# The engines' orders set for a softmax done one head ahead, three heads begun in the last projection group, and an out projection in sixteen turns

## The chip, the cores and the metric

One Trainium2 chip, one NeuronCore. The metric is the device time of one execution in microseconds. Engines: PE (TensorE), DVE (VectorE), ACT (ScalarE), POOL (GpSimd), SP (SyncE, which issues nearly all of the DMAs here).

## What is computed

A gated block: cross-attention with 32 heads of 128 on 8 sequences of 128 tokens (512 channels), then a feed-forward layer with eight low-rank experts of which the two best are weighed in. All is float32.

```python
h = layernorm(x); hn = rmsnorm(h) * ln_weight
q, k, v = hn @ w_q.T, ctx @ w_k.T, ctx @ w_v.T           # 8 x 128 x (32 heads x 128)
score = einsum('bqhd,bkhd->bhqk', q, k) + position_bias  # masked with -inf
attn = einsum('bhqk,bkhd->bqhd', softmax(score), v)
x = x + tanh(g_xattn) * (h + attn @ w_out.T)
y = layernorm(x)
r = y @ W_base.T + b_base; top2 = top_k(softmax(y @ W_gate.T), 2)   # weights renormalised
x = x + tanh(g_ffn) * (r + sum_over_experts(((y @ A_e.T) * route_e) @ B_e.T))
```

## The kernel before

The program writes each engine's order out by hand and orders engines by semaphores; an engine runs its instructions strictly in that order, a DMA queue too.

**Accuracy.** A float32 product is made of three fp32r matmuls: each operand is split in a rounded part (`_hi`, ACT copies into an fp32r tile) and a rest (`_lo`, DVE or POOL subtract), and hi x hi, hi x lo and lo x hi are added in PSUM (`three`). Scores, values and transposes are done in plain float32 (two records each).

**Projection, 12 groups.** Groups 0 to 3 make v, 4 to 7 k, 8 to 11 q, eight heads each, and store them to DRAM scratch (`v_scr`, `k_scr`, `q_scr`). A group is one 2x2 block product done in seven products instead of eight (P1, P2, P5, P6, P7, P4, P3 in PE's order), each for four places (PSUM banks `chain[t]` and `extra[t]`) with 2 x 3 matmuls of 512 columns: 168 matmuls a group. The four weight blocks A11, A12, A21, A22 of a group are loaded by SP (`reload_w`). POOL makes their sums (`sum_p5`, `sum_p7`, `sum_p6`, `sum_p3`, in that order with `make_lo` of P1, P2 and P4), ACT rounds (`next_hi(g, i)` makes the rounded weights of step i for group g + 1), DVE takes the other rests (`next_lo`). Between the products ACT keeps partial sums (`keep_p1` after P1, `keep_u2` after P6, `keep_u3` after P7) and makes the block c21 after P4; DVE makes c11 (after P2, from kept_p1), c22 (from kept_u3 and P5) and c12 (after P3). PE's P5 at a place waits for c11 there, P6 for `p1_kept`, P7 for `u2_kept`, P4 for `u3_kept`, P3 for c22; the next group's P2 waits for c12. SP stores the blocks from a ring of six buffers for DVE and two for ACT. In group 7 the right-hand operand changes from the context to the normalised x, so its sums and forms (`token_sum`, `make_t_hi`, `make_t_lo`) are made anew. In groups 4 to 7 PE also turns two tiles of x each (eight transposes a group).

**Into the heads.** The last group runs its places in two halves, (0, 1) and then (2, 3). Heads 0 and 1 have their loads in `load_first` and their scores made by PE inside the second half. K and Q of head 2, its position bias and K and Q of head 3 are issued by SP after the last stores, then `acc` (x as the running sum, 2 MB), which DVE scales in `begin_sum`: four tiles behind head 0, four behind head 1.

**Heads.** Iteration h of PE: scores of head h + 2 for sequences 0 to 3 (half 0), the out tiles `before`, `attend(h, 0)`, scores of half 1, the out tiles `after` with the eight transposes of head h + 1's probabilities put between their matmuls, `attend(h, 1)`. For each half of the scores: DVE adds the full bias (mask and position, made by POOL in one buffer, `add_bias`) into `probs`, takes the negated maximum; ACT does four exps with their sums (`exp_scores`); DVE makes the scale factors (`prob_scales`: a reciprocal and a 128x4 product); POOL multiplies (`scale_probs`); PE transposes; ACT copies (`copy_probsT`); PE attends with v; ACT rounds the result (`attn_rounded`), DVE takes the rest (`attn_rest`).

**Out projection.** Heads are taken together in turns (`TURNS`); while the heads of turn n run, the eight token tiles of turn n - 1 are put out, 3 x (heads of the turn) matmuls a tile, into one of two banks (`out_bank`), and DVE adds each into `acc` (`add_out`); PE's tile m waits until tile m - 2 is added. `tiles_at(h)` deals the tiles over the heads of the running turn: four a head in a turn of two, two a head in a turn of four. The last turn's tiles are put out in the feed-forward part. ACT and POOL split the head's 128x512 piece of w_out (`piece_hi`, `piece_lo`).

In DVE's iteration before the change, both halves' factors of head h + 1 stand first, then half 0 of head h + 2 (bias, maximum), adds, the rest of (h, 0), half 1 of h + 2, adds, the rest of (h, 1).

## Time and profile before

| | us |
|---|---|
| runs shown: median (lowest to highest) | 909.78 (909.44 to 911.39) |
| the profiled execution | 909.38 |
| its span, first to last instruction | 907.6 |
| mean granted clock of TensorE | 0.977 |
| PE / DVE / ACT / POOL busy | 851.3 / 481.0 / 422.5 / 417.6 |

The span runs from group 0 (to 48.6 us) through eleven further groups (to 489), the heads (to 849) and the feed-forward part. PE's busy time is modelled, since matmuls are pipelined: the spacing of the matmuls' starts tells more than their durations. The clock has two levels, 2.4 and 1.2 GHz; a granted share below 1 is a mean over a stretch.

### The profile page before, as it was taken

To read this page: it belongs to the slowest core of one execution; us is meant where nothing else is said; L and a number is where in the kernel's file an instruction comes from. 1 tells how busy PE (TensorE), PEld (TensorE's weight loads), DVE (VectorE), ACT (ScalarE), POOL (GpSimd) and SP (SyncE) were. 2 spreads that over 40 slices of the span, in tenths; PEclk is the share of its full clock that TensorE was granted. 3 is DMA by queue.
4 is the path that set the end of the run, shared out by engine and by line. 5 is a ranking of instruction groups with operands and counts; after the bars stand their busy time and mean duration, and the time that the engine had idled before them with its cause. 6 is when DMAs were issued, how large, how long until landed. Compare 5 with 4: busy or idle time off the path is not lost.

```text
span 907.6 us, 12552 instructions
## 1 busy us (share of the span) xinstructions
PE 851.3 (94%) x4338; PEld 711.2 (78%) x4338; DVE 481.0 (53%) x794; ACT 422.5 (47%) x1043; POOL 417.6 (46%) x301
## 2 busy tenths in 40 slices
PE   8979999999999899999996788799999999989997
PEld 6768888888888778888885767678888888878886
DVE  6864444434424763432432575666556655565664
ACT  5534444444545354344433545555555555554332
POOL 0274537245361715435131455555555555454365
PEclk9999999999999989999998789999999999999999
DMA  5455663646446163534485737555555555351001
GB/s 208 163 177 193 232 206 131 221 140 209 175 139 219 56 222 135 197 132 147 157 266 186 265 132 229 169 170 177 192 181 171 168 176 185 127 175 59 12 36 59
DMA packets 93135, 149.62 MB, mean 165 GB/s; under 512 B 7312, under 2 KB 44304, under 8 KB 93072
## 3 DMA queue, kind: packets, MB, share of 16 engines
q1 hardware_dynamic: 93072, 148.81, 48.6%
q8 instruction: 35, 0.57, 0.3%
q14 instruction: 28, 0.23, 0.1%
HBM read 96.36 MB, written 52.43 MB: 164 GB/s over the span
## 4 chain that ended last, share of the span: by engine, by line
PE 56%; DVE 16%; ACT 15%; issue 8%; DMA 2%; POOL 2%; SPq 0%; ACTq 0%; DVEq 0%; POOLq 0%
PE chain L1231 9%; PE chain L1232 9%; PE chain L1233 9%; ACT probs L736 8%; PE extra L1231 8%; PE extra L1233 7%; PE extra L1232 7%; DVE probs L1058 4%; DVE neg_max L1065 4%; ACT attn_hi L761 3%; ACT probsT L754 3%; DVE attn_lo L1082 2%; PE extra L1369 1%; PE extra L1372 1%; PE extra L1375 1%
## 5 line engine op out<-in xcount | busy, mean ns | idle before, releaser
L510 POOL TENSOR_TENSOR w_lo<-w_raw,w_hi 128x1024 fp32r<-128x1024 f32 x33 | 81.9, 2483 | 211.7 <-ACT w_hi L629 211.7
L736 ACT ACTIVATE probs<-probs,neg_max 128x128 f32<-128x128 f32 x256 | 99.7, 391 | 165.9 <-DVE neg_max L1065 165.9
L1369 PE MATMUL extra<-wo_hi,attn_hi 128*128 128x512 f32 x240 | 105.6, 440 | 6.2 <-DVE acc L1091 4.8
L1082 DVE TENSOR_TENSOR attn_lo<-chain,attn_hi 128x512 fp32r<-128x512 f32 x64 | 44.3, 692 | 121.4 <-ACT attn_hi L761 121.4
L1231 PE MATMUL chain<-t_hi,w_hi 128*128 128x512 f32 x256 | 101.2, 395 | 3.4 <-ACT kept_p L667 3.4
L1372 PE MATMUL extra<-wo_lo,attn_hi 128*128 128x512 f32 x240 | 102.4, 427 | 0.0
L1375 PE MATMUL extra<-wo_hi,attn_lo 128*128 128x512 f32 x240 | 101.8, 424 | 0.0
L1233 PE MATMUL chain<-t_hi,w_lo 128*128 128x512 f32 x256 | 100.6, 393 | 0.0
L1232 PE MATMUL chain<-t_lo,w_hi 128*128 128x512 f32 x256 | 100.6, 393 | 0.0
L538 POOL TENSOR_TENSOR full_bias<-mask_bias,pos_bias 128x1024 f32<-128x1024 f32 x32 | 76.5, 2392 | 51.9 <-DMA pos_bias<-in_bias 42.0
L629 ACT ACTIVATE w_hi<-w_raw 128x1024 fp32r<-128x1024 f32 x59 | 62.3, 1057 | 81.5 <-PE extra L1233 66.1
L547 POOL TENSOR_TENSOR probs<-probs,prob_scale 128x512 f32<-128x512 f32 x64 | 66.5, 1040 | 65.8 <-DVE prob_scale L1075 62.5
L554 POOL TENSOR_TENSOR wo_lo<-wo_raw,wo_hi 128x512 fp32r<-128x512 f32 x32 | 40.9, 1277 | 96.6 <-ACT wo_hi L748 96.6
L1342 PE MATMUL extra<-ident,probs 128*128 128x128 f32 x256 | 68.5, 286 | 15.7 <-POOL probs L547 15.7
L859 DVE TENSOR_TENSOR w_lo<-w_sum,w_hi 128x1024 fp32r<-128x1024 f32 x24 | 38.2, 1590 | 84.2 <-ACT w_hi L629 84.1
L1355 PEld LDWEIGHTS chain<-probsT,v 128*128 128x128 f32 x512 | 68.0, 196 | 14.0 <-ACT probsT L754 9.7
L1330 PE MATMUL chain<-kT,qT 128*128 128x128 f32 x512 | 71.2, 285 | 7.2 <-DMA qT<-q_scr 7.2
L1355 PE MATMUL chain<-probsT,v 128*128 128x128 f32 x512 | 69.8, 280 | 8.2 <-ACT probsT L754 8.2
L1231 PE MATMUL extra<-t_hi,w_hi 128*128 128x512 f32 x192 | 74.9, 390 | 0.0
L1233 PE MATMUL extra<-t_hi,w_lo 128*128 128x512 f32 x192 | 74.7, 389 | 0.0
L1232 PE MATMUL extra<-t_lo,w_hi 128*128 128x512 f32 x192 | 74.7, 389 | 0.0
L1330 PEld LDWEIGHTS chain<-kT,qT 128*128 128x128 f32 x512 | 65.9, 202 | 7.7 <-DMA qT<-q_scr 7.7
(154 smaller groups left out, 1866.4 us busy)
## 6 DMA issues: line engine op xcount, KB each, us to landing
...
```

The costliest lines, as they stand in the source:

```text
L510: pool.tensor_tensor(w_lo[i][:, :], w_from[i][:, :], w_hi[i][:, :].bitcast(F32), ALU.subtract).then_inc(w_lo_made[i], 1)
L538: pool.tensor_tensor(full_bias[:, :, :], mask_bias[:, :, :], pos_bias[p][:, :].unsqueeze(1).broadcast_to([P, B, P]), ALU.add).then_inc(bia ...
L736: ins = act.activation(probs[p][:, b, :], probs[p][:, b, :], ACT.Exp, bias=neg_max[:, p, b:b + 1], scale=1.0, accum_out=sums[:, p, b:b + 1])
L1231: pe.matmul(to, lh, rh, start=start, stop=False, skip_group_check=True)
L1232: pe.matmul(to, lh, rl, start=False, stop=False, skip_group_check=True)
L1233: return pe.matmul(to, ll, rh, start=False, stop=stop, skip_group_check=True)
L1330: ins = pe.matmul(score[half][:, (b % HALF) * P:(b % HALF + 1) * P], qT[p][:, at], kT[p][:, at], start=True, stop=True)
L1342: ins = pe.transpose(turned[half][:, (b % HALF) * P:(b % HALF + 1) * P], probs[h % 2][:, b, :], ident[:, :])
L1355: ins = pe.matmul(attended[half][:, (b % HALF) * P:(b % HALF + 1) * P], v[h % 3][:, b, :], probsT[h % 2][:, b, :], start=True, stop=True)
L1369: pe.matmul(bank, ah[:, at], wh, start=first, stop=False, skip_group_check=True)
L1372: pe.matmul(bank, ah[:, at], wl, start=False, stop=False, skip_group_check=True)
L1375: ins = pe.matmul(bank, al[:, at], wh, start=False, stop=final, skip_group_check=True)
```

## The change

- `TURNS` becomes sixteen turns of two heads; `MOST` stays 4 (the size of the buffers).
- Start: the two halves of the first token block are loaded from ACT's DMA queue instead of SP's, and P1 of group 0 takes its first half of the channels for all four places before the second.
- Groups: `next_hi` of P6 on ACT and `next_lo` of P6 on DVE move behind keep_u3 and c22. In group 0, P2's rounding moves behind P5's and P7's; in group 1, those of P6, P4 and P3 and their rests move behind keep_p1 and c11.
- Last group: SP loads bias, K, Q (heads 2 and 3) and v of head 2 between the last stores. PE makes the scores of head 2 before P3; DVE, ACT and POOL take head 1's softmax to its end and head 2's as well.
- Heads: DVE's factors and POOL's scaling of head h + 2 are done in iteration h, half by half, instead of those of head h + 1; `add_bias(h + 3)` stands between POOL's two scalings; `attn_rounded` and `attn_rest` of (h, 1) move to iteration h + 1, ACT's copies are parted, and the bias loads come one head earlier.

```diff
@@ -46,12 +46,12 @@
-TURNS = (2, 2, 4, 4, 4, 4, 4, 4, 2, 2)
+TURNS = (2,) * (H // 2)
 TURN_OF = [n for n, size in enumerate(TURNS) for _ in range(size)]
 FIRST_OF = [sum(TURNS[:n]) for n in range(len(TURNS))]
 LAST_TURN = len(TURNS) - 1
 LAST = H - 1
-MOST = max(TURNS)
+MOST = 4
@@ -291,7 +291,6 @@
                 at = slice(c * BANK, (c + 1) * BANK)
                 sp.dma_start(w_raw[A11][:, at], w_v[0, A11, :, at]).then_inc(first_w_loaded[c], 16)
-                sp.dma_start(t_raw[B11][:, c, :], ctx[B11, :, c, :]).then_inc(first_t_loaded[c], 16)
             load_w(0, A12)
             load_t(B21)
@@ -422,8 +421,15 @@
                     elif g + 2 < GROUPS:
                         reload_w(g + 2, A11)
+                    if g == GROUPS - 1 and places[0] == 2:
+                        load_bias(2)
+                        load_kq(2)
                     for t in places:
                         store_c22(g, t)
+                    if g == GROUPS - 1 and places[0] == 2:
+                        load_bias(3)
+                        load_kq(3)
+                        load_v(2)
                     if g == 0:
                         reload_w(1, A22)
@@ -438,20 +444,17 @@
                         reload_w(2, A21)
-            load_kq(2)
-            load_bias(2)
-            load_kq(3)
             sp.dma_start(acc[:, :, :], x.rearrange("b p d -> p b d")).then_inc(acc_loaded, 16)
             next_piece = 2
             for h in range(H):
-                if h + 2 < H:
+                if 0 < h and h + 2 < H:
                     load_v(h + 2)
                 while next_piece < len(split) and next_piece <= pieces_at(h)[-1] + 1:
                     load_piece(next_piece)
                     next_piece += 1
-                if h + 3 < H:
-                    load_bias(h + 3)
+                if h + 4 < H:
+                    load_bias(h + 4)
                 if h == 4:
                     wait_stored(GROUPS - 1)
@@ -539,14 +542,13 @@
                                    ALU.add).then_inc(bias_made, 1)
-            def scale_probs(h):
+            def scale_probs(h, half):
                 p = h % 2
-                for half in range(2):
-                    a, b = HALF * half, HALF * (half + 1)
-                    pool.wait_ge(scale_made, 2 * h + half + 1)
-                    pool.tensor_tensor(probs[p][:, a:b, :], probs[p][:, a:b, :],
-                                       prob_scale[:, p, a:b].unsqueeze(2).broadcast_to([P, HALF, P]),
-                                       ALU.mult).then_inc(probs_scaled, 1)
+                a, b = HALF * half, HALF * (half + 1)
+                pool.wait_ge(scale_made, 2 * h + half + 1)
+                pool.tensor_tensor(probs[p][:, a:b, :], probs[p][:, a:b, :],
+                                   prob_scale[:, p, a:b].unsqueeze(2).broadcast_to([P, HALF, P]),
+                                   ALU.mult).then_inc(probs_scaled, 1)
             def piece_lo(n):
@@ -555,14 +557,22 @@
             add_bias(0)
             add_bias(1)
-            scale_probs(0)
+            scale_probs(0, 0)
+            scale_probs(0, 1)
+            add_bias(2)
+            scale_probs(1, 0)
+            scale_probs(1, 1)
+            add_bias(3)
+            scale_probs(2, 0)
+            scale_probs(2, 1)
             for h in range(H):
-                if h + 2 < H:
-                    add_bias(h + 2)
-                if h + 1 < H:
-                    scale_probs(h + 1)
                 for n in pieces_at(h):
                     piece_lo(n)
+                if h + 2 < H and h > 0:
+                    scale_probs(h + 2, 0)
+                    if h + 3 < H:
+                        add_bias(h + 3)
+                    scale_probs(h + 2, 1)
             pool.wait_ge(base_bias_loaded, 16)
@@ -688,6 +698,8 @@
                     make_t_hi(0, i)
+            for c in range(2):
+                act.dma_start(t_raw[B11][:, c, :], ctx[B11, :, c, :]).then_inc(first_t_loaded[c], 16)
             first_hi(0)
             first_hi(1)
@@ -704,26 +716,27 @@
             for t in range(PLACES):
                 make_c21(0, t)
-            for i in (S_P2, S_P5, S_P7):
+            for i in (S_P5, S_P7, S_P2):
                 next_hi(0, i)
             for g in range(1, GROUPS - 1):
-                if g == 1:
-                    next_hi(0, S_P6)
-                    next_hi(0, S_P4)
-                next_hi(g - 1, S_P3)
+                if g > 1:
+                    next_hi(g - 1, S_P3)
                 for t in range(PLACES):
                     keep_p1(g, t)
...
                         copy_x(2 * (g - V_GROUPS))
                         copy_x(2 * (g - V_GROUPS) + 1)
+                if g == 1:
+                    for i in (S_P6, S_P4, S_P3):
+                        next_hi(0, i)
                 next_hi(g, S_P1)
                 next_hi(g, S_P2)
...
                 for t in range(PLACES):
                     keep_u2(g, t)
-                next_hi(g, S_P6)
                 for t in range(PLACES):
                     keep_u3(g, t)
+                next_hi(g, S_P6)
                 next_hi(g, S_P7)
                 for t in range(PLACES):
@@ -783,25 +796,30 @@
                 keep_u3(g, t)
             exp_scores(1, 0)
+            exp_scores(1, 1)
             for t in (2, 3):
                 make_c21(g, t)
-            exp_scores(1, 1)
+            exp_scores(2, 0)
+            exp_scores(2, 1)
             for h in range(H):
-                if h + 2 < H:
-                    exp_scores(h + 2, 0)
-                attn_rounded(h, 0)
+                if h > 0:
+                    attn_rounded(h - 1, 1)
                 if h == H // 2:
...
                 for n in pieces_at(h):
                     piece_hi(n)
-                if h + 2 < H:
+                if 0 < h and h + 2 < H:
+                    exp_scores(h + 2, 0)
+                attn_rounded(h, 0)
+                if h + 1 < H:
+                    copy_probsT(h + 1, 0)
+                if 0 < h and h + 2 < H:
                     exp_scores(h + 2, 1)
                 if h + 1 < H:
-                    copy_probsT(h + 1, 0)
                     copy_probsT(h + 1, 1)
-                attn_rounded(h, 1)
+            attn_rounded(LAST, 1)
             def make_y(t):
@@ -1018,14 +1036,17 @@
                 if g == 1:
                     next_lo(0, S_P7)
-                    next_lo(0, S_P6)
-                next_lo(g - 1, S_P4)
-                next_lo(g - 1, S_P3)
+                else:
+                    next_lo(g - 1, S_P4)
+                    next_lo(g - 1, S_P3)
                 if g == 3:
                     dve.wait_ge(x_moments_made, B)
...
                 for t in range(PLACES):
                     make_c11(g, t)
+                if g == 1:
+                    for i in (S_P6, S_P4, S_P3):
+                        next_lo(0, i)
                 ln_stage(g)
                 next_lo(g, S_P1)
@@ -1034,9 +1055,9 @@
                     sum_last_token(1)
                 next_lo(g, S_P5)
-                next_lo(g, S_P6)
                 for t in range(PLACES):
                     make_c22(g, t)
+                next_lo(g, S_P6)
                 next_lo(g, S_P7)
                 if 3 <= g < 7:
@@ -1065,15 +1086,14 @@
                                   negate=True).then_inc(max_made, 1)
-            def prob_scales(h):
+            def prob_scales(h, half):
                 p = h % 2
-                for half in range(2):
-                    a, b = HALF * half, HALF * (half + 1)
-                    dve.wait_ge(exp_made, 2 * h + half + 1)
-                    dve.reciprocal(sums_inv[:, p, a:b], sums[:, p, a:b]).then_inc(sums_inverted, 1)
-                    dve.wait_ge(sums_inverted, 2 * h + half + 1)
-                    dve.tensor_tensor(prob_scale[:, p, a:b], sums_inv[:, p, a:b], row_scale[:, a:b],
-                                      ALU.mult).then_inc(scale_made, 1)
+                a, b = HALF * half, HALF * (half + 1)
+                dve.wait_ge(exp_made, 2 * h + half + 1)
+                dve.reciprocal(sums_inv[:, p, a:b], sums[:, p, a:b]).then_inc(sums_inverted, 1)
+                dve.wait_ge(sums_inverted, 2 * h + half + 1)
+                dve.tensor_tensor(prob_scale[:, p, a:b], sums_inv[:, p, a:b], row_scale[:, a:b],
+                                  ALU.mult).then_inc(scale_made, 1)
             def attn_rest(h, half):
@@ -1115,31 +1135,41 @@
             for t in (2, 3):
                 make_c11(g, t)
-            prob_scales(0)
+            prob_scales(0, 0)
+            prob_scales(0, 1)
             bias_and_max(1)
             for t in (2, 3):
                 make_c22(g, t)
+            prob_scales(1, 0)
+            prob_scales(1, 1)
+            bias_and_max(2)
             for t in (2, 3):
                 make_c12(g, t)
+            prob_scales(2, 0)
+            prob_scales(2, 1)
             for h in range(H):
                 before, after = tiles_at(h)
-                if h + 1 < H:
-                    prob_scales(h + 1)
-                if h + 2 < H:
+                ahead = 0 < h and h + 2 < H
+                if ahead:
                     add_scores_bias(h + 2, 0)
                     take_max(h + 2, 0)
+                if h > 0:
+                    attn_rest(h - 1, 1)
                 for n, t in before:
                     add_out(n, t)
+                if ahead:
+                    prob_scales(h + 2, 0)
                 attn_rest(h, 0)
-                if h + 2 < H:
+                if ahead:
                     add_scores_bias(h + 2, 1)
                     take_max(h + 2, 1)
+                    prob_scales(h + 2, 1)
                 for n, t in after:
                     add_out(n, t)
-                attn_rest(h, 1)
                 if h < TURNS[0]:
                     for t in range(HALF * h, HALF * (h + 1)):
                         begin_sum(t)
+            attn_rest(LAST, 1)
             def make_x1(t):
@@ -1245,11 +1275,18 @@
                 return ((w_hi[i][:, own], w_lo[i][:, own]), (t_hi[i][:, c, :], t_lo[i][:, c, :]))
+            def first_products():
+
+                for c in range(2):
+                    pe.wait_ge(first_w_lo, c + 1)
+                    pe.wait_ge(first_t_lo, c + 1)
+                    for t in range(PLACES):
+                        ins = three(chain[t][:, :], *operands(0, S_P1, t, c), start=c == 0, stop=c == 1)
+                        if c == 1:
+                            ins.then_inc(products, 1)
+
             def product(g, i, t, to, start):
                 for c in range(2):
-                    if g == 0 and i == S_P1 and t == 0:
-                        pe.wait_ge(first_w_lo, c + 1)
-                        pe.wait_ge(first_t_lo, c + 1)
                     ins = three(to, *operands(g, i, t, c), start=start and c == 0, stop=c == 1)
                 ins.then_inc(products, 1)
@@ -1263,17 +1300,18 @@
             def forms_made(g, i):
-                if not (g == 0 and i == S_P1):
-                    pe.wait_ge(w_lo_made[i], g + 1)
+                pe.wait_ge(w_lo_made[i], g + 1)
                 if (g == 0 and i != S_P1) or g == X_FIRST:
                     n = 0 if g == 0 else 1
...
             def do_p1(g, places):
+                if g == 0:
+                    first_products()
+                    return
                 forms_made(g, S_P1)
                 for t in places:
-                    if g > 0:
-                        pe.wait_ge(c21_made, placed(g - 1, t))
+                    pe.wait_ge(c21_made, placed(g - 1, t))
                     product(g, S_P1, t, chain[t][:, :], True)
                     if t == 1 and V_GROUPS <= g < X_FIRST:
@@ -1404,15 +1442,18 @@
                     do_p7(g, places)
                     do_p4(g, places)
+                    if beside:
+                        make_scores(2, 0)
+                        make_scores(2, 1)
                     do_p3(g, places)
             for h in range(H):
                 before, after = tiles_at(h)
-                if h + 2 < H:
+                if 0 < h and h + 2 < H:
                     make_scores(h + 2, 0)
                 for n, t in before:
                     put_out_next(n, t)
                 attend(h, 0)
-                if h + 2 < H:
+                if 0 < h and h + 2 < H:
                     make_scores(h + 2, 1)
                 todo = [(h + 1, b) for b in range(B)] if h + 1 < H else []
```

## Rows read from the trace of the kernel before

**Rows 1.** The page: the span, and busy time, share and instructions of PE.

```profile
span 907.6 us, 12552 instructions
PE 851.3 (94%) x4338; PEld 711.2 (78%) x4338; DVE 481.0 (53%) x794; ACT 422.5 (47%) x1043; POOL 417.6 (46%) x301
```

**Rows 2.** Stretches: from:to us, length, busy by engine (instructions), granted clock, DMA, GB/s.

```profile
48.56:93.63 45.07, 39.98 (x170) 32.31 (x168) 27.55 (x30) 20.27 (x28) 25.76 (x10) 0.96 0.50 169
93.63:131.71 38.08, 38.08 (x170) 31.53 (x169) 18.71 (x24) 16.60 (x24) 19.10 (x8) 1.00 0.64 217
286.73:331.95 45.22, 41.77 (x177) 34.16 (x176) 28.90 (x25) 23.39 (x37) 19.35 (x7) 0.92 0.42 147
...
488.69:533.75 45.06, 28.75 (x146) 25.04 (x145) 21.67 (x42) 16.73 (x62) 19.35 (x13) 0.70 0.69 232
533.75:595.12 61.37, 52.32 (x339) 44.99 (x337) 38.63 (x73) 31.97 (x116) 30.89 (x23) 0.97 0.61 196
595.12:789.53 194.41, 184.92 (x1154) 157.71 (x1153) 116.97 (x217) 103.83 (x379) 102.88 (x73) 1.00 0.52 171
789.53:849.22 59.69, 57.09 (x330) 48.71 (x329) 35.66 (x59) 26.77 (x86) 29.93 (x23) 1.00 0.34 105
```

**Rows 3.** Chain that ended last, heads 29 and 30: start us, us, what.

```profile
826.63 0.23 PE extra L1369
...
829.61 0.23 PE extra L1369
...
833.03 0.89 PE chain L1355 x8
...
841.31 0.89 PE chain L1355 x8
```

**Rows 4.** The same chain, heads 12 to 26, first and last of a repeated link.

```profile
632.95 0.87 issue
...
784.15 0.87 issue
```

**Rows 5.** Groups by line, 600 to 780 us: busy, mean ns, idle before and releaser.

```profile
L736 ACT ACTIVATE probs<-probs,neg_max 128x128 f32<-128x128 f32 x133 | 51.8, 391 | 85.9 <-DVE neg_max L1065 85.9
L538 POOL TENSOR_TENSOR full_bias<-mask_bias,pos_bias 128x1024 f32<-128x1024 f32 x17 | 40.9, 2407 | 0.0
...
L1082 DVE TENSOR_TENSOR attn_lo<-chain,attn_hi 128x512 fp32r<-128x512 f32 x34 | 23.5, 692 | 70.8 <-ACT attn_hi L761 70.8
...
L761 ACT ACTIVATE attn_hi<-chain 128x512 fp32r<-128x512 f32 x33 | 19.1, 579 | 0.0
```

**Rows 6.** Timeline of DVE: start us, us, what.

```profile
643.68 1.01 DVE L1075 TENSOR_TENSOR prob_scale<-sums_inv,row_scale 128x4 f32<-128x4 f32 x1
...
794.60 1.34 DVE L1075 TENSOR_TENSOR prob_scale<-sums_inv,row_scale 128x4 f32<-128x4 f32 x1
```

**Rows 7.** Timelines of SP and PE at 490, and acc's load (KB, us to landing).

```profile
490.20 0.43 SPq L359 DMA_DIRECT2D kT<-k_scr  x1
...
496.31 2.08 PE L1330 MATMUL chain<-kT,qT 128*128 128x128 f32 x8 [7.24 <-DMA qT<-q_scr]
...
acc<-in_x SPq DMA_DIRECT2D x1, 2048.0 KB, 11.9
```

**Rows 8.** Chain that ended last, second group.

```profile
45.60 3.77 DMA w_raw<-in_w_v
...
60.82 1.05 ACT kept_p L655 x2
...
65.70 0.43 PE extra L1232
```

**Rows 9.** Timelines of ACT and PE, eighth group; in brackets the wait before.

```profile
315.80 1.06 ACT L629 ACTIVATE w_hi<-w_sum 128x1024 fp32r<-128x1024 f32 x1 [5.35 <-POOL w_sum L498]
...
318.44 0.77 PE L1231 MATMUL chain<-t_hi,w_hi 128*128 128x512 f32 x1 [3.45 <-ACT kept_p L667]
```

**Rows 10.** Timeline of PE at the start.

```profile
8.64 0.47 PE L1231 MATMUL chain<-w_hi,t_hi 128*128 128x512 f32 x1 [1.44 <-DVE t_lo L854]
```

## The prediction

> **What bounds the kernel now.** The page first [rows 1]: PE is busy 94% of 907.6 us. No step is taken off PE and none is given to it, so the change can only win back time in which PE stands or runs at its lower clock. To size that, I cut the span where PE changes from one piece of work to the next [rows 2]. A group of the projection without loss takes 38.08 us (93.63 to 131.71, the third); the second takes 45.07 and the eighth 45.22, in which eight transposes of x are due as well (0.9 us by the price below). So 7.0 and 6.2 us are lost there.
>
> For the heads I price PE's work by the spacing in the chain where nothing waits, in head 29 [rows 3]: 15 matmuls of 512 columns from 829.61 to 833.03, 0.228 us each; nine of them with eight transposes between from 826.63 to 829.61, so (2.98 - 9 x 0.228) / 8 = 0.116 for a transpose; 0.89 for half a head's scores or values. A head with 24 out matmuls is 24 x 0.228 + 4 x 0.89 + 8 x 0.116 = 9.96 us, one without out matmuls 4.49. Against that the stretches of rows 2 read:
> - 488.69 to 533.75 (the projection's last matmul, heads 0 to 2): 0.23 + 2 x 4.49 + 9.96 = 19.2 of work in 45.06, 25.9 lost.
> - 533.75 to 595.12 (heads 3 to 8; heads 4 to 7 have 12 out matmuls, since the turn before them is short): 2 x 9.96 + 4 x 7.22 = 48.8 in 61.37, 12.6 lost.
> - 595.12 to 789.53 (heads 9 to 26): 18 x 9.96 = 179.3 in 194.41, 15.1 lost.
> - 789.53 to 849.22 (head 27, heads 28 and 29 with 48 out matmuls each, heads 30 and 31 without scores): 9.96 + 2 x 15.43 + 8.18 + 7.25 = 56.3 in 59.69, 3.4 lost.
>
> **What waits in the heads.** The chain repeats the same link every 10.80 us: (784.15 - 632.95) / 14 [rows 4]. It isn't PE's: it is a ring of DVE and ACT, the maximum of the next half, its four exps, ACT's copies that stand behind them in order, the rounding rest, then the next half. ACT waits 85.9 us for maxima over 17 heads, 5.1 per head, and DVE 70.8 us for ACT's rounding, 4.2 per head [rows 5]. Since the ring sets the pace, the 12-matmul heads also take 10.8, and the matmuls missing there are paid again in heads 28 and 29.
>
> **The change, part by part, in this profile's clock.**
>
> *Heads in the steady state.* Let 0 be PE's start on scores(h+2, 0). Unhindered, PE has scores 0 to 0.89, two out tiles of six matmuls to 3.61, attend to 4.51, scores to 5.40, a tile with six transposes to 7.46, one with two to 9.06, attend to 9.96. Durations for the rest are those of rows 5 (0.69 for each of DVE's operations on 512 elements, of which one that waits for nothing starts 0.61 after the last); a result is read some 0.18 us after the next matmul's start. DVE: bias 1.07, maximum 1.79 to 2.48, rest of (h-1, 1), both waiting adds until 4.6; scale factors 4.6 (exps end at 4.15). ACT rounds the attended half at 4.7, DVE takes its rest 5.3 to 6.0, bias to 6.6, maximum to 7.3. ACT copies the transposes at 6.95 to 7.45, does four exps to 9.0; DVE has its factors at 9.4 and the last two adds by 10.6. The next bias is due at 11.0: DVE has 0.4 us to spare. PE's next tile needs the first of those adds (10.0) at 10.82. POOL's full bias, due at 11.0, is made 6.65 to 9.05, its scaling by 10.5, needed at 15.3. Without PE the ring is 0.72 + 0.70 + 1.83 + 0.36 + 0.61 + 0.72 + 0.70 + 1.65 + 0.36 + 1.22 = 8.9 us. So PE becomes the bound, at 9.96.
> The 16 turns of two add 48 adds on DVE (15 x 8 against 9 x 8 in the loop), 48 x 0.61 to 0.68 = 29 to 33 us; two more per head fit in the 4.2 us that DVE waits in each [rows 5]. If that cover were gone, each would cost its 0.6. PE's matmul count stays. Every head from 2 to 29 has 24 out matmuls, so the 12.6, 15.1 and 3.4 go: 31.1 us gained. Head 30 of the kernel before has the new shape, four tiles of six: from 833.92 to 842.20 [rows 3] it takes 8.28, for 8.18 of work.
>
> *Port.* The small product of a half's factors (128x4) lasts 1.01 us beside POOL's scaling of the other half at 643.68, and 1.34 at 794.60 [rows 6], where DVE's other operations keep their 0.69. In the new order POOL's 2.40 us full bias starts as DVE ends its second bias, and the product comes 2.45 us later: 0.05 us behind its end. I take 0 and keep 0 to 0.3 per head (28 x 0.3 = 8 us).
> The Trainium skill (SBUF - State Buffer, Who interferes with whom) says that a DVE instruction with two SBUF inputs and a GpSimd instruction that reads SBUF exclude each other for a whole instruction, and that whichever issues first goes first. By this rule, which the 1.01 agrees with, the new place of the full bias is the danger of this change, and the last rival below is what it would make of it.
>
> *The way into the heads.* The last half group ends on PE at 489; with scores(2) ahead of P3 it ends at 490.7. Now PE waits 7.24 us there for K and Q of head 2, whose loads SP issues at 490.20 behind the last stores [rows 7]. In the new order these stand behind store_c11, at 473.8; bias 3, K and Q 3 and v(2) follow store_c22 at 485.5, and what they wait for (bias_made 2 at 473.6, scores of head 1 at 480.9) is past, so the two late c21 stores behind them aren't held. Head 1's factors, head 2's bias and maxima are taken on DVE 485.8 to 490.5; c12 slips by 2 us to 491.8, with SP's stores. ACT's c21 slips by 1.2 us behind exp(1, 1): read next by attend(0, .) at 490.7. PE then has heads 0 and 1 up to 497.1 without a wait.
> What is late next is acc. Its load (2 MB, 11.9 us to landing [rows 7], behind 2 MB of K and Q) is issued at 492.2, with some 1.5 MB ahead of it: it lands near 500; I keep 497 to 504.5. DVE reaches begin_sum at 494.2, not 508 as now, and in order stands until 500.2; behind it queue bias and maximum of head 3 and attn_rest(0, 1), for which PE's attend(1, 1) waits from 497.1 to 504.3, 7 us, after which PE is at half clock for some matmuls, as after other waits of this kernel (0.43 apart [rows 8]). Then out tile 3 waits for DVE's second begin_sum until 514.8, and head 4 starts at 529.5. From 488.0 to 529.5 there are 2.7 (P3) + 2.7 + 4.5 + 2 x 9.96 = 29.8 us of work, so 11.7 are lost in place of 25.9: 14.2 gained (7 to 19 by the landing).
>
> *Second group.* Its chain [rows 8]: A12, issued at 45.60 behind the stores of c21, lands at 49.37, the roundings that ACT has queued behind A12 follow, P5 is rounded at 50.35, DVE's c12 comes at 53.93; then ACT rounds P6, P4 and P3 before it keeps p1 at 60.82, so PE waits for c11 until 64.94, and then has 0.43 between matmuls for some 3 us. With P5 ahead of P2 on ACT, it is rounded at 45.7; DVE's subtraction waits for POOL until 48.2 and ends at 49.35, c12 follows, and P2 starts at 54.0 instead of 54.76. With keep_p1 ahead of P6, c11 is there at 55.5 and P5 starts at 59.5 unhindered. P6 and P3 are rounded by 59.6, needed from 64.9. Gain 6.5 of 7.0 (4 to 7, since the loads of group 2 keep their own waits).
>
> *Eighth group.* PE waits 3.45 us for keep_u3 at 318.44 [rows 9]: ACT stands 5.35 us on P6's sum, which POOL makes behind the token sums, and keep_u3 is behind that; then twelve matmuls at 0.43. With keep_u3 and c22 ahead of P6 both are ready before PE asks (311; 316 for 320); P6's forms come at 318, needed at 342. Gain 6.2 (5 to 6.3). In the other groups P6's forms come one step later, needed four steps on: 0.
>
> *Start.* The two first token loads go to ACT's queue, and all four places take the first half before the second. PE's 12 matmuls of 2.7 us fill its 1.44 us wait at 8.64 [rows 10]. But P5 waits for DVE's string of 1.2 us operations that begins with P2's forms, whose weights move little: 0.9 (0 to 1.8). ACT's two issues (0.43 each on SP [rows 7]) are done before the first weights land: 0.
> The Trainium skill (DMA: Bandwidth & Descriptors, Issuing engines are not separate DMA queues) holds that issuing from two engines saves the issue time alone, since all transfers run on the same 16 DMA engines. By it the earlier issue gives next to nothing, and the gain is 0 to 0.5 less; no row shows two rings at once.
>
> **Sum.** 0.9 + 6.5 + 6.2 + 14.2 + 31.1 = 58.9. The profiled execution took 909.38, its span 907.6, so 1.8 lie outside; the median of the runs shown is 909.78. 909.4 - 58.9 = **850.5 us**.
>
> **Rivals.** (a) The steps hold: 850.5 (843 to 857), 0.6. (b) DVE's spare 0.4 us is too small and the period is set by DVE and ACT at about 10.35, half way between 9.96 and 10.80: 28 x 0.4 = 11, 862; for it, the tie of ACT's copy and the second maximum at 7.4; 0.15. (c) The ring is only turned round and stays at 10.80: 28 x 0.84 = 24, 874; against it, the factors no longer stand between the rest and the next bias; 0.07. (d) acc lands by 497, and the way in costs 7 us less: 843 or below; 0.1. (e) The new roundings in groups 1 and 8 only move the wait: +9, 859; 0.05. (f) Slower: POOL's full bias and a scaling (2.40 + 1.04) come in front of DVE's second product in every head, the last two adds stand behind it and PE's next tile waits for them. That ring (scores 0.89, bias, maximum, exps, factors, add, two tiles, attend) is 8.9 us without it, so it decides from 3.1 us of waiting per head (12.0, where 850.5 + 28 x 2.1 reaches 909); with 3.4 it gives 850.5 + 28 x 2.4 = 917. Nothing in the rows makes POOL start late enough; 0.02. No change: 0.01.
>
> The range must leave out no more than 2 in 10: from 841, the lower half of (d), to 866, which takes in (b) and (e). (f) and (c), no change and the rest of (d) are left out: 0.15. This kernel can be told from no change from about 0.2%: faster 0.97, same 0.01, slower 0.02.
>
> **What would show it.** A span of 9.9 to 10.0 us per head from head 4 on, with no ACT or DVE in the chain there; groups 2 and 8 at about 38.5 and 39; one half-clock stretch, near 500 less what was gained before, with PE waiting for attn_lo or for probsT and DVE for acc. I am wrong if the chain between heads is still exps and maxima, if PE waits for the adds, or if begin_sum isn't what DVE stands on.

## The result and the profile after

The changed kernel takes 866.6 us (864.6 to 868.6) where the kernel before takes 909.6 (909.4 to 911.4) beside it: a ratio of 0.952 [0.950, 0.955]. 850.5 was forecast, 841 to 866 as the range: the direction holds, the gain is 43 us in place of 59, and the time lies just outside. The profiled execution took 868.60, the longest of the four runs shown, so some of what it loses is its own. The page of the changed kernel, span, engines and chain; where before PE was 94% busy [rows 1], it is 96%, and PE makes up 86% of the chain:

```profile
span 866.8 us, 12696 instructions
...
PE 835.6 (96%) x4338; PEld 704.8 (81%) x4338; DVE 488.5 (56%) x842; ACT 428.1 (49%) x1043; POOL 419.6 (48%) x301
...
PE 86%; DVE 5%; DMA 4%; ACT 2%; issue 2%; POOL 1%; SPq 0%; DVEq 0%; ACTq 0%; POOLq 0%
```

The stretches that answer to [rows 2], cut at the same places of PE's work (from:to us, length, busy by engine, granted clock, DMA share, GB/s):

```profile
49.67:90.06 40.39, 38.36 (x170) 31.45 (x169) 26.11 (x30) 17.80 (x25) 26.47 (x10) 1.00 0.55 185
...
283.16:322.13 38.97, 38.97 (x177) 32.36 (x176) 28.86 (x25) 22.94 (x37) 17.09 (x7) 1.00 0.41 142
480.67:517.55 36.88, 22.34 (x130) 19.71 (x129) 20.31 (x39) 15.42 (x56) 16.87 (x12) 0.77 0.71 246
517.55:577.61 60.06, 60.06 (x387) 52.63 (x386) 41.47 (x84) 35.87 (x126) 33.97 (x24) 1.00 0.61 200
577.61:757.85 180.24, 180.24 (x1155) 157.81 (x1154) 125.92 (x250) 105.93 (x371) 103.09 (x73) 1.00 0.58 192
757.85:808.42 50.57, 46.25 (x282) 39.72 (x281) 30.85 (x58) 26.34 (x84) 26.83 (x20) 1.00 0.30 99
```

| stretch | before | after | gained | forecast |
|---|---|---|---|---|
| up to the second group | 48.56 | 49.67 | -1.1 | 0.9 |
| second group | 45.07 | 40.39 | 4.7 | 6.5 |
| eighth group | 45.22 | 38.97 | 6.2 | 6.2 |
| last matmul of P3, heads 0 to 2 | 45.06 | 36.88 + 1.78 (scores of head 2, now ahead of P3) | 6.4 | 14.2 |
| heads 3 to 31 | 315.47 | 290.87 | 24.6 | 31.1 |
| sum | | | 40.8 | 58.9 |

The span fell by just these 40.8 (907.6 to 866.8). Of the 58.9 forecast, 18.1 are missing: 2.0 at the start, 1.8 in the second group, 7.8 in the way into the heads, 6.5 in the heads. A head from 3 to 26 takes (60.06 + 180.24) / 24 = 10.01 us, so 24 x 0.05 = 1.2 of the 6.5 lie there; the rest is at the end. PE's waits from 40 to 810 us name the places (us in total, times, longest):

```profile
PE chain L1393 <- DVE attn_lo L1102: 11.3, 1, 11.3
PE extra L1407 <- DVE acc L1111: 7.6, 3, 3.3
PE chain L1261 <- ACT kept_u L671: 2.0, 1, 2.0
```

**The way in.** Timelines of DVE and PE in the changed kernel (start us, us, what; in brackets the wait before):

```profile
494.57 1.92 DVE L1122 TENSOR_SCALAR acc<-acc,x_factor,x_shift 128x512 f32<-128x512 f32 x4 [10.33 <-DMA acc<-in_x]
...
504.03 3.60 DVE L1122 TENSOR_SCALAR acc<-acc,x_factor,x_shift 128x512 f32<-128x512 f32 x4
```

```profile
498.56 2.04 PE L1393 MATMUL chain<-probsT,v 128*128 128x128 f32 x8 [11.27 <-DVE attn_lo L1102]
...
510.20 0.79 PE L1407 MATMUL extra<-wo_hi,attn_hi 128*128 128x512 f32 x1 [3.27 <-DVE acc L1111]
```

DVE stands 10.33 us on acc with `attn_rest(0, 1)` behind it in order, PE stands on that, and later on the first adds behind the second batch. That batch takes 3.60 us where the first took 1.92; on POOL a scaling and a piece's rest run beside it:

```profile
504.19 1.28 POOL L549 TENSOR_TENSOR probs<-probs,prob_scale 128x512 f32<-128x512 f32 x1 [0.36 <-DVE prob_scale L1095]
505.44 1.45 POOL L556 TENSOR_TENSOR wo_lo<-wo_raw,wo_hi 128x512 fp32r<-128x512 f32 x1
```

Three experiments below leave this part as it is (`e3_piece_behind`, `e4_u2_first`, `e6_after_old_turns`). In their profiles the stretch of 36.88 us takes 33.9 to 34.3, and the wait of 11.27 takes 9.7 to 9.8; in a fourth (`e2_start_sp`) the stretch takes 37.4. So some 3 us of this stretch change from one execution to the next.

**The end of the heads.** Heads 27 and 29 take 11.86 and 13.15 us. Heads 26 to 30 have a second piece to round (W_base and w_b), which ACT has ahead of `exp(h + 2, 0)`. The longest pieces of the chain there (start us, us, what):

```profile
748.60 4.43 DMA wo_raw<-in_w_base
...
753.59 1.63 ACT probs L749 x8
...
769.90 0.53 SPq L365
770.47 5.51 DMA wo_raw<-in_w_base
...
776.55 1.63 ACT probs L749 x8
...
782.71 0.70 DVE acc L1111
```

SP issues that load only behind v of head h + 2, whose place comes free when head h - 1 is attended; the load takes 4.4 to 5.5 us, the exps stand behind it on ACT, and the adds behind the late exps' factors on DVE.

**Second group.** ACT rounds P2 of the next group when A12 lands, and `keep_u2`, for which PE's P7 waits 2.0 us, stands behind that (timeline of ACT):

```profile
70.98 1.06 ACT L639 ACTIVATE w_hi<-w_raw 128x1024 fp32r<-128x1024 f32 x1 [8.30 <-DMA w_raw<-in_w_v]
...
72.89 2.04 ACT L671 ACTIVATE kept_u<-chain 128x512 f32<-128x512 f32 x4
```

### The profile page after: what moved, and what is told of

Read it like the earlier page. It is cut to its first block, busy times and chain, and to the rows that moved or that the text cites. A ratio compares the mean times of both kernels' runs of the same rounds, so it can differ in the third digit from the quotient of the medians.

```text
span 866.8 us, 12696 instructions
## 1 busy us (share of the span) xinstructions
PE 835.6 (96%) x4338; PEld 704.8 (81%) x4338; DVE 488.5 (56%) x842; ACT 428.1 (49%) x1043; POOL 419.6 (48%) x301
## 4 chain that ended last, share of the span: by engine, by line
PE 86%; DVE 5%; DMA 4%; ACT 2%; issue 2%; POOL 1%; SPq 0%; DVEq 0%; ACTq 0%; POOLq 0%
PE chain L1261 10%; PE chain L1262 10%; PE chain L1263 10%; PE extra L1261 8%; PE extra L1262 8%; PE extra L1263 8%; PE extra L1407 6%; PE extra L1413 6%; PE extra L1410 6%; PE chain L1393 6%; PE chain L1368 5%; PE extra L1380 3%; DMA acc<-in_x 1%; ACT probs L749 1%; DMA wo_raw<-in_w_base 1%
## 5 line engine op out<-in xcount | busy, mean ns | idle before, releaser
L1111 DVE TENSOR_TENSOR acc<-extra,acc 128x512 f32<-128x512 f32 x120 | 80.1, 687 | 8.7 <-PE extra L1413 8.3
L1393 PE MATMUL chain<-probsT,v 128*128 128x128 f32 x512 | 68.3, 277 | 11.3 <-DVE attn_lo L1102 11.3
L935 DVE TENSOR_TENSOR dve_out<-extra,kept_p 128x512 f32<-128x512 f32 x48 | 33.1, 691 | 63.8 <-PE extra L1263 63.8
L941 DVE TENSOR_TENSOR dve_out<-kept_p,extra 128x512 f32<-128x512 f32 x48 | 32.3, 686 | 64.1 <-ACT kept_p L677 61.3
L1368 PE MATMUL chain<-kT,qT 128*128 128x128 f32 x512 | 68.0, 277 | 0.0
L1368 PEld LDWEIGHTS chain<-kT,qT 128*128 128x128 f32 x512 | 63.1, 194 | 0.2
```

Source lines behind the costliest of these rows:

```text
L1111: dve.tensor_tensor(acc[:, t, :], out_bank[t % 2][:, :], acc[:, t, :], ALU.add).then_inc(out_added, 1)
L1368: ins = pe.matmul(score[half][:, (b % HALF) * P:(b % HALF + 1) * P], qT[p][:, at], kT[p][:, at], start=True, stop=True)
L1393: ins = pe.matmul(attended[half][:, (b % HALF) * P:(b % HALF + 1) * P], v[h % 3][:, b, :], probsT[h % 2][:, b, :], start=True, stop=True)
```

## The experiments

Each starts from the changed kernel, unless it says otherwise; times are medians.

### The way into the heads: DVE's order, acc's landing, both

`e1_sum_at_add`:

```diff
                 for n, t in before:
+                    if n == 0:
+                        begin_sum(t)
                     add_out(n, t)
...
                 for n, t in after:
+                    if n == 0:
+                        begin_sum(t)
                     add_out(n, t)
-                if h < TURNS[0]:
-                    for t in range(HALF * h, HALF * (h + 1)):
-                        begin_sum(t)
```

> The changed kernel, with DVE's eight begin_sums (the first step of the sum on acc) no longer in two batches at the ends of heads 0 and 1, but each just ahead of the add_out that needs it. The theory: the way into the heads loses 19.6 us because DVE stands on acc's load (landing 494.5) with attn_rest(0, 1) behind it in order, and then because the second batch (3.60 us for four) stands in front of the adds. Then PE should go through head 1 in about 4.6 us, wait only at the third out tile until acc is there and one begin_sum and one add are done (about 496), and lose 5 to 7 us in heads 1 and 2 together: 13 us off (10 to 16), about 853.5 for 866.6. Rival one: acc's landing itself sets the way in, whatever DVE does meanwhile; then 0 to 4 off. Rival two: eight more operations of 0.5 to 0.9 us between bias, maxima and adds in heads 2 and 3 make DVE the bound there; heads 2 and 3 then last 12 to 13 us and about 8 come off.

857.75 us, 0.943 [0.941, 0.946]: 8.9 off, where 10 to 16 were expected. From P3's last matmul to the end of head 4 it takes 48.66 us in place of 56.90. PE goes through head 1 as expected, and then comes a wait that neither theory had (timeline of PE):

```profile
493.71 2.08 PE L1369 MATMUL chain<-kT,qT 128*128 128x128 f32 x8 [8.00 <-DMA qT<-q_scr]
```

K and Q of head 4 are queued behind acc's 2 MB. So DVE's standing cost 8 us between these two profiles (5 to 6 against `e3_piece_behind` and `e4_u2_first`, where the stretch takes 54.3 and 53.9), and under it lay a second limit, the transfers. The second rival came true in small: head 4 takes 11.2 to 11.3 us in the four profiles with begin_sums between the adds and sixteen turns (here, `e7_acc_early`, `e9_all`, `e10_all_warm`), with a wait of PE of 0.9 to 1.0 for an add, where the changed kernel has 10.0.

`e12_acc_only` changes the landing alone: acc in quarters, each loaded when the projection's buffers under it are free.

```diff
+            def load_acc(a):
+                sp.dma_start(acc[:, a:a + 2, :],
+                             x[a:a + 2, :, :].rearrange("b p d -> p b d")).then_inc(acc_loaded[a // 2], 16)
                         load_kq(2)
+                        load_acc(0)
+                        load_acc(4)
...
                         load_kq(3)
+                        load_acc(2)
                         load_v(2)
...
-            sp.dma_start(acc[:, :, :], x.rearrange("b p d -> p b d")).then_inc(acc_loaded, 16)
...
                     load_kq(h + 4)
+                if h == 0:
+                    load_acc(6)
```

> The changed kernel with acc in four quarters as in the run with early quarters, but with the begin_sums where the change has them, in two batches of four at the ends of heads 0 and 1: the landing alone, to set beside the place of the begin_sums alone (857.75) and both together (856.57). The theory: two things lay on top of each other in the way in, DVE standing on acc and K and Q of head 4 standing behind acc's 2 MB. With tiles 0 to 3 there when DVE comes to the first batch, attend(1, 1) waits no longer; PE waits 3 to 4 us for K and Q of head 4, and the second batch, which needs tiles 6 and 7 (behind K and Q 4, landing near 492), holds the adds of head 2 by 2 to 4 us. Loss of the way in 7 to 9 us in place of 19.6: about 856 (854 to 859). This is also the price of the forecast's rival (d), in which an earlier acc was to bring 7 us. The rival: the begin_sums in batches cost the same wherever acc lands (DVE reaches the adds late by itself): 862 or more.

856.7 us (855.2 to 864.3), 0.944 [0.939, 0.949]; the stretch takes 46.27 us. The loss of the way in is 9 us (46.27 less 37.3 of work by the forecast's prices: 0.23, 2.7 for head 0, 4.5 for head 1, 3 x 9.96; 19.6 in the changed kernel), as expected, but the waits aren't those expected: `attend(1, 1)` still waits 3.0 us, since the first batch takes 4.10 us beside POOL; then the first add comes 1.94 late (timeline of PE):

```profile
488.10 2.04 PE L1401 MATMUL chain<-probsT,v 128*128 128x128 f32 x8 [3.04 <-DVE attn_lo L1110]
...
499.75 0.50 PE L1415 MATMUL extra<-wo_hi,attn_hi 128*128 128x512 f32 x1 [1.94 <-DVE acc L1119]
```

`e7_acc_early` has both edits.

> The changed kernel, with the begin_sums just ahead of their adds as in the run before this set, and acc loaded in four quarters: tiles 0, 1, 4 and 5 (1 MB) behind K and Q of head 2, where the DMA engines are idle for some 10 us; tiles 2 and 3 behind K and Q of head 3; tiles 6 and 7 behind K and Q of head 4. The theory: with the begin_sums out of the way, the way in is bound by the transfers: K and Q of head 4 land at 493.7 because 2 MB of acc are in front of them at some 0.39 MB per us, and PE waits 8.0 us for them. With 1.5 MB less ahead of them they land 3.8 us earlier, PE waits 3 to 4.5 us, and 4 to 5 us come off against 857.75: about 853.5 (851 to 855). Rival: the transfers are not the bound but SP's order with its waits; K and Q 4 are issued no earlier, and 0 to 1 us come off.

856.6 us, 0.940 [0.938, 0.942]. In the stretch the theory holds: 43.87 us, 4.8 less than with the place alone, and PE's wait for K and Q of head 4 is 3.3. On the clock only 1.2 show, and the 851 to 855 expected are missed: in its profile the first group's P5 starts 1.6 us later and heads 27 to 29 take 1.9 us more than in `e1_sum_at_add`, both parts that the edit doesn't touch. The three medians, 857.8, 856.7 and 856.6, don't show that both edits together are worth more than the landing alone.

### The end of the heads, and what the turns bring

`e3_piece_behind`:

```diff
-                for n in pieces_at(h):
-                    piece_hi(n)
+                piece_hi(pieces_at(h)[0])
...
                     copy_probsT(h + 1, 1)
+                for n in pieces_at(h)[1:]:
+                    piece_hi(n)
```

(and POOL's `piece_lo` likewise, behind `scale_probs(h + 2, 1)`).

> The changed kernel, with the rounding of the extra pieces (W_base and w_b, heads 26 to 30) moved on ACT from ahead of exp(h + 2, 0) to the end of the head, and its rest on POOL behind both scalings. The theory: heads 27 and 29 last 11.86 and 13.15 us in place of 10.01 because ACT stands in order on the load of the extra piece with the exps behind it. Then every head from 3 to 29 lasts 10.0, and 5 us come off (4 to 5.3): about 861.6. Rival one: the load only comes late because SP's queue is held; the wait moves to the next head's own piece, and 0 to 2 come off. Rival two: the later rests of the pieces hold up the first product with W_base behind the heads; then the tail is longer by what the heads gain.

859.2 us, 0.945 [0.942, 0.947]. Heads 27 to 29 take 30.26 us in place of 35.02, and the tail behind the heads is no longer than before (58.3 us for 58.4). The row of these three heads:

```profile
753.08:783.34 30.26, 30.21 (x194) 26.28 (x193) 21.31 (x44) 19.73 (x68) 18.76 (x15) 1.00 0.48 147
```

So 4.8 us hung on the place of the extra pieces in ACT's and POOL's order, as expected. The span is 9.6 shorter; the rest, 2.1 at the start and 2.6 in heads 1 and 2, lies where the edit changes nothing.

`e5_before_turns` is the kernel before with the new turns alone:

```diff
-TURNS = (2, 2, 4, 4, 4, 4, 4, 4, 2, 2)
+TURNS = (2,) * (H // 2)
```

> The kernel before, with the sixteen turns of two heads alone; every order of the engines as before. The theory: the ring of DVE and ACT sets 10.80 us per head whatever PE has to do, so heads 4 to 7 keep their 10.8 with 24 out matmuls in place of 12, and heads 28 and 29 fall from 15.4 to 10.8, while the two more adds per head fit in the time that DVE waits: 9 us off (7 to 10), about 901, and the chain of the heads still DVE and ACT. Rival one: the turns are what makes PE the bound; then heads last 10.0 and 30 us come off, 879. Rival two: the two more adds per head stand in the ring, 0.6 us each over 26 heads; then nothing comes off or the kernel is up to 20 us slower.

906.5 us, 0.992 [0.990, 0.995]: 5 off. Its stretches, heads 9 to 26 and 27 to 31:

```profile
600.35:794.76 194.41, 185.00 (x1154) 159.19 (x1153) 138.53 (x253) 103.94 (x381) 102.61 (x73) 1.00 0.52 172
794.76:847.50 52.74, 46.53 (x283) 39.79 (x281) 36.14 (x59) 25.33 (x81) 27.71 (x21) 1.00 0.38 118
```

194.41 to the hundredth, 10.80 a head: the ring keeps its pace with two more adds in each, and turns alone don't make PE the bound. Against [rows 2], heads 27 to 31 gain 7.0, not 9: heads 27 to 29 take 12.0 each. ACT doesn't wait for the extra piece's load there, but SP, which has one more piece to issue, stands until that piece's buffer is free, with the bias load behind it. So POOL's full bias starts late, and DVE's first product of factors, 0.16 us in a steady head, runs beside it and ends with it (timelines of POOL and DVE):

```profile
796.50 2.39 POOL L538 TENSOR_TENSOR full_bias<-mask_bias,pos_bias 128x1024 f32<-128x1024 f32 x1 [1.79 <-DMA pos_bias<-in_bias]
```

```profile
797.59 1.32 DVE L1075 TENSOR_TENSOR prob_scale<-sums_inv,row_scale 128x4 f32<-128x4 f32 x1
```

It takes 1.32, 1.54 and 1.33 us in the three heads, which is the 1.2 us that they are over the ring. Heads 3 to 8 take 63.60 and give 2.2 back, so those with 12 matmuls had not all been at 10.8.

`e6_after_old_turns` is the changed kernel with the old turns:

```diff
-TURNS = (2,) * (H // 2)
+TURNS = (2, 2, 4, 4, 4, 4, 4, 4, 2, 2)
```

> The changed kernel, with the old turns (two of two heads, six of four, two of two). The theory: with the softmax an iteration ahead PE is the bound in the heads by itself, also with turns of four: heads 9 to 26 last 10.0; heads 4 to 7, with 12 out matmuls, fall to the ring's 8.9 (4 x 1.1 = 4.4 off), heads 28 and 29, with 48, take 15.5 (10.9 more), of which the waits for the extra pieces (5.2) are hidden in part: 2 to 7 us slower than the changed kernel, about 871. Rival: without the new turns the ring stays at 10.8, and heads 9 to 26 last that: 15 us more on top, about 886.

860.1 us, 0.943 [0.940, 0.946]: faster than the changed kernel by 6.5, which no theory had. Heads 4 to 7, 9 to 26, 28 and 29:

```profile
523.40:552.62 29.22, 29.22 (x211) 26.33 (x210) 20.82 (x44) 20.58 (x74) 19.17 (x14) 1.00 0.83 269
562.78:743.01 180.23, 180.23 (x1154) 157.82 (x1153) 105.27 (x217) 108.06 (x380) 105.74 (x74) 1.00 0.58 193
753.02:783.83 30.81, 30.81 (x179) 26.47 (x177) 15.14 (x31) 14.84 (x53) 14.34 (x11) 1.00 0.26 78
```

Heads of 12 out matmuls take 7.3 us, not 8.9: PE is the bound in them too, so the work saved there pays for the 48 matmuls of heads 28 and 29. The extra pieces' loads cost nothing here, and that isn't the 48 matmuls alone: in head 27 ACT stands 3.7 us on such a load too, and the head, whose 24 matmuls make two tiles with two adds where the sixteen turns have four and four, takes 10.01 us (11.86 in the changed kernel). Heads 3 to 31 together take 285.9 in place of 290.9. The softmax an iteration ahead does the whole of the steady gain; the sixteen turns cost 5.0 in the new order, about what `e3_piece_behind` gets back. In this profile the start and heads 1 and 2, which the edit doesn't touch, are shorter too, by 1.8 and 2.6.

### POOL's full bias

`e8_bias_last`:

```diff
                     scale_probs(h + 2, 0)
+                    scale_probs(h + 2, 1)
                     if h + 3 < H:
                         add_bias(h + 3)
-                    scale_probs(h + 2, 1)
```

> The changed kernel, with POOL's full bias of head h + 3 behind both scalings of head h + 2 instead of between them. By the numbers of the forecast: the full bias then starts only when the second scaling is done (about 10.5 in the head's own time) and lasts 2.40, so DVE's next bias comes at 12.9 in place of 11.0, and the two halves' bias, maximum, exps, factors and scaling stand in one ring with it: heads of 12 to 13 us in place of 10.0, 55 to 85 us slower than the changed kernel: 920 to 950, slower than the kernel before. Rival: POOL has time enough and only the port decides (the product of the factors waits or doesn't): then the time stays within 3 us of 866.6.

897.0 us, 0.984 [0.982, 0.986]: 30 slower than the changed kernel, about half of what was expected, and still faster than the kernel before. 18 heads take 202.83 us, 11.27 each, and the timeline of POOL shows the ring:

```profile
583.62:786.45 202.83, 189.28 (x1154) 160.54 (x1153) 125.28 (x252) 105.72 (x378) 103.26 (x73) 1.00 0.51 171
```

```profile
641.41 2.39 POOL L541 TENSOR_TENSOR full_bias<-mask_bias,pos_bias 128x1024 f32<-128x1024 f32 x1
...
651.68 1.04 POOL L549 TENSOR_TENSOR probs<-probs,prob_scale 128x512 f32<-128x512 f32 x1 [3.16 <-DVE prob_scale L1095]
652.68 2.39 POOL L541 TENSOR_TENSOR full_bias<-mask_bias,pos_bias 128x1024 f32<-128x1024 f32 x1
```

From the end of the bias (643.80) to that of the next second scaling (652.72) are 8.9 us, not the 10.5 of the estimate; with 2.39 that is the 11.27. The place of the full bias is worth 1.26 us a head, and POOL's order alone decides it: DVE's products of factors keep their 0.16 us in all of these heads.

### Start and second group

`e2_start_sp`:

```diff
                 sp.dma_start(w_raw[A11][:, at], w_v[0, A11, :, at]).then_inc(first_w_loaded[c], 16)
+                sp.dma_start(t_raw[B11][:, c, :], ctx[B11, :, c, :]).then_inc(first_t_loaded[c], 16)
...
-            for c in range(2):
-                act.dma_start(t_raw[B11][:, c, :], ctx[B11, :, c, :]).then_inc(first_t_loaded[c], 16)
```

> The changed kernel, with the two first token loads back on SP's queue, each behind its half of the weights, as in the kernel before; the order of the first products stays as changed. The theory: with both queues at work from 0.72 us on, four loads share the transfer and the first half of the weights lands at 5.39 in place of 3.77; back on one queue it lands at 4.0 or before, the first product starts near 6.2 in place of 7.52, and 1 to 2 us come off: about 865. The rival: it is the new order of the first products, whose 12 matmuls are done before the second half is there, that costs; then the first product starts earlier but the end of P1 and all behind it stay within 0.5 us, 866.6. Nearest to no difference: P5 waits for DVE's string and not for P1 (0 off).

866.6 us, 0.951 [0.949, 0.954]: no difference. ACT's timelines show why, first of the changed kernel, then of the experiment (weights and tokens, first and second half):

```profile
5.42 0.63 ACT L624 ACTIVATE w_hi<-w_raw 128x512 fp32r<-128x512 f32 x1 [2.49 <-DMA w_raw<-in_w_v]
...
7.03 0.61 ACT L626 ACTIVATE t_hi<-t_raw 128x512 fp32r<-128x512 f32 x1
```

```profile
3.77 0.63 ACT L625 ACTIVATE w_hi<-w_raw 128x512 fp32r<-128x512 f32 x1 [1.77 <-DMA w_raw<-in_w_v]
...
7.88 0.63 ACT L627 ACTIVATE t_hi<-t_raw 128x512 fp32r<-128x512 f32 x1 [1.30 <-DMA t_raw<-in_ctx]
```

On two queues the first load lands 1.65 us later and the last at least 0.85 sooner. The Trainium skill (DMA: Bandwidth & Descriptors, Issuing engines are not separate DMA queues) says that transfers issued from several engines interleave on the same 16 DMA engines; the trace agrees, at no gain and no loss.

`e4_u2_first`:

```diff
                 next_hi(g, S_P1)
-                next_hi(g, S_P2)
-                next_hi(g, S_P5)
+                if g > 1:
+                    next_hi(g, S_P2)
+                    next_hi(g, S_P5)
                 for t in range(PLACES):
                     keep_u2(g, t)
+                if g == 1:
+                    next_hi(g, S_P2)
+                    next_hi(g, S_P5)
```

> The changed kernel, with ACT's keep_u2 of the second group ahead of the roundings of P2 and P5 for the third (as the order was: P1, P2, P5, keep_u2; now P1, keep_u2, P2, P5). The theory: the 2.2 us that PE loses at the second group's P7 come from ACT, which stands 8.30 us on the load of A12 with keep_u2 behind it; they go, and 2 us come off (1.5 to 2.3): about 864.6. The rival: the forms of P2 and P5 of the third group then come some 6 us later, POOL's and DVE's sums behind them, and the wait moves into the third group: 0 off, or up to 3 us slower.

865.0 us, 0.951 [0.949, 0.953]. The second group takes what a group without loss takes; in the third 0.4 us come back at P1. So about 1.9 of 866.6 hung on it; the medians, 1.6 apart, agree but can't settle so little.

```profile
49.66:87.75 38.09, 38.09 (x170) 31.53 (x169) 24.15 (x28) 17.73 (x24) 25.89 (x10) 1.00 0.52 176
```

### Everything together

`e9_all` has the edits of `e7_acc_early`, `e3_piece_behind` and `e4_u2_first`, and one more; `e10_all_warm` adds `WARM_UP = 12` (9 before), `e11_all_old_turns` the old turns.

```diff
                         load_kq(2)
+                        load_v(2)
                         load_acc(0)
...
                         load_acc(2)
-                        load_v(2)
```

> What the runs so far point to, together: the changed kernel with the begin_sums at their adds, acc in quarters as in the run with early quarters, v of head 2 moved up to the same idle stretch of the DMA engines (behind K and Q of head 2), the extra pieces at the end of their heads, and keep_u2 of the second group ahead of P2 and P5. Against that run's 856.57: keep_u2 2.2 off, the extra pieces 6.4 off (1.8 + 4.6 lost in heads 27 and 29 of its profile), and v(2), in its 512-byte pieces, no longer ahead of K and Q of head 4 (2 to 3 of PE's 3.3 us of waiting off): 845.5 (843 to 849). Rival: the way in only finds the next late transfer (piece 2 or v of head 3) and keeps its 6.8 us: 848 or more.

> The run beside it with twelve warm-up matmuls ahead of the first product in place of nine, so that PE doesn't stand for the 1.0 to 1.7 us between the last of them (ending at 5.85) and the first product. In the profiles so far with the changed start, the granted clock is full from somewhere between 4.6 and 11.4 us on, falls again at 8.0 in two of them, and P2 of the first group ends between 18.4 and 20.7 (22.7 in a kernel with the old start). The theory: that spread comes from PE's pause; without it the first products run at 0.23 us each and P2 ends at 18.4 to 18.9: 0 to 2 us off against the run beside it, on the median about 1. The rival: the moment at which the clock rises has nothing to do with the pause, and the spread stays; or the longer warm-up holds up the first product by its own 0.5 us: no difference.

> The run with everything together, with the old turns (two of two heads, six of four, two of two). The theory, after the run in which the old turns alone came out 6.5 us faster than the changed kernel: the sixteen turns of two bring nothing in time once the softmax is an iteration ahead, since PE is the bound with either; they only uncover the loads of the extra pieces, which the 48-matmul heads 28 and 29 hid. With those pieces behind the exps both shapes give the same: within 2 us of the run beside it. The rival: the even shape is worth something by itself (heads 3 and 4 or the end); then this is 3 us or more slower.

`e9_all`: 845.97 us (845.0 to 847.6), 0.929 [0.927, 0.931], 0.5 from what was expected and faster than both kernels. That it came so near is in part luck: against the profile of `e7_acc_early`, moving v gave 1.4 of the 2 to 3 us expected, and an earlier start, which the sum didn't have, 1.3. The stretch of 56.90 takes 42.38 us; of the waits in it this one is left, and one of 0.95 for an add in head 4 (timeline of PE):

```profile
485.76 1.16 PE L1383 MATMUL chain<-kT,qT 128*128 128x128 f32 x8 [1.89 <-DMA qT<-q_scr]
```

`e11_all_old_turns`: 845.99 us, 0.929 [0.927, 0.932]. With the pieces out of the way both shapes of turns give the same time. `e10_all_warm`: 845.37 us (845.0 to 846.1), 0.929 [0.927, 0.930]; 0.6 less than the run beside it, whose profile happens to have the full clock from the first product on as well, so this run doesn't show whether PE's pause is the cause. `e2_start_sp` speaks against it: its first product comes 0.04 us after the last warm-up matmul, and its first matmuls come 0.43 us apart all the same. The cause stays open.

## Why the prediction was right and where it was wrong

**Steady heads: right.** 9.96 forecast, 10.01 measured, no ACT or DVE in the waits from head 3 to 26; rivals (b), (c) and (f) fall. The reason given for the 31.1 was right (the order, not the matmul count), but the ring's length was not: 8.9 us was put down for it, and `e6_after_old_turns` has heads at 7.3. It changed nothing in the sum, since PE's 9.96 stood above either.

**Port: right in this order.** The factors' product comes just behind the full bias and takes 0.16 us, where [rows 6] had 1.01 and 1.34 (timelines of POOL and DVE of the changed kernel):

```profile
624.47 2.39 POOL L541 TENSOR_TENSOR full_bias<-mask_bias,pos_bias 128x1024 f32<-128x1024 f32 x1 [0.86 <-DVE probs L1079]
```

```profile
627.05 0.16 DVE L1095 TENSOR_TENSOR prob_scale<-sums_inv,row_scale 128x4 f32<-128x4 f32 x1
```

The wait that rival (f) builds on exists: in `e5_before_turns` the product runs beside the full bias in heads 27 to 29 and takes 1.32 to 1.54 us, 1.2 a head, far from the 3.4 with which (f) would have decided; the 1.34 of [rows 6] is the same, as POOL's full bias runs there from 793.57 to 795.92. `e8_bias_last` is not that wait but POOL's order, at 1.26 a head. No run has the full bias ahead of the second product in every head.

**The way in: mechanism right, three sizes off.** The forecast has DVE, "in order", standing "until 500.2". Its times are those of the kernel before: P3 ends at 490.7 in it and at 480.90 in the trace, so 9.8 come off each of them. The load is issued at 482.74 (482.4 forecast), but lands 4.3 us later than taken, near the upper bound given; `attend(1, 1)` follows 4.1 late (498.56 for 494.5). From there to the third out tile it is 11.6 us in place of 10.5, with a second batch of 3.60 us where the first took 1.92: 1.1 more. And the half clock, which the forecast names and doesn't price for this tile and the next, costs the other 2.7: the nine matmuls and eight transposes from 510.20 on take 5.71 us for 2.98. Together 7.9 (the table's 7.8 but for rounding). The last of these differs between executions: in `e3_piece_behind` and `e6_after_old_turns` the tile's first matmul takes 0.51 us, here 0.79, and from its start to the end of head 2 it is 6.26 us, here 7.35. What the forecast didn't see is the limit beneath: K and Q of head 4 behind acc's 2 MB, which shows once DVE no longer stands (`e1_sum_at_add`). Rival (d)'s 7 us, for a landing by 497 in place of 500.2, is of the right size: against a load that came 4.3 later still, acc's quarters alone bring 10.6 us in the stretch (8.0 against `e3_piece_behind`).

**The end of the heads: a step that wasn't there.** That "the 12.6, 15.1 and 3.4 go" fails for the last term: heads 27 to 31 take 50.57 us for 45.3 of work by the forecast's prices. The forecast moved `exp(h + 2, 0)` on ACT and named what stands ahead of it in a steady head, but not that heads 26 to 30 have a second piece in that place. ACT now stands on that load with the exps behind it: 4.8 to 5 us (`e3_piece_behind`, `e6_after_old_turns`). With the old order ACT doesn't wait for it (`e5_before_turns`), and with the old turns its wait costs PE nothing (`e6_after_old_turns`); only the two parts of the change together bring the loss, and the forecast put nothing down for it.

**Second group: mis-sized.** 6.5 forecast, 4.7 measured: "the loads of group 2 keep their own waits" was seen, and the range went down to 4, but the value taken left out that `keep_u2` stands behind one of them (`e4_u2_first`). **Eighth group: right**, 6.2. So rival (e) falls too.

**Start: right in size, undone by PE's pace.** In the ten profiles with the changed start and nine warm-up matmuls, P5 of group 0 starts at 18.4 to 18.8 us in six, 0.7 to 1.1 ahead of the 19.49 of the kernel before: the 0.9 of the forecast. In four, the changed kernel's among them, it starts at 20.0 to 20.7, since the first products come 0.43 us apart. Timelines of PE at the start, of the changed kernel and of `e1_sum_at_add`:

```profile
8.94 0.63 PE L1261 MATMUL chain<-w_hi,t_hi 128*128 128x512 f32 x1
9.37 0.63 PE L1262 MATMUL chain<-w_lo,t_hi 128*128 128x512 f32 x1
```

```profile
7.65 0.40 PE L1262 MATMUL chain<-w_hi,t_hi 128*128 128x512 f32 x1
7.88 0.39 PE L1263 MATMUL chain<-w_lo,t_hi 128*128 128x512 f32 x1
```

0.43 and 0.23 apart fit the two levels of the clock, 1.2 and 2.4 GHz. The trace's record of the granted clock agrees: in `e8_bias_last`, one of the four, it is 0.66 from 7.5 to 9 us and 0.60 from 9 to 12; in the other three the record begins, at full clock, only at 10.1 to 11.2 us, in the six by 6.4 (the views count the time before it as full). The clock at the start stood in no step; it is worth 1.2 to 2.3 us in an execution.

**The range.** The landing's upper bound was inside it; the extra pieces were in no case, and the start's clock in none. With those 5 and 2 us the time would have lain inside.
